# Three loads of x, each cut into transfers of 35, 35, 35, 21 and 2 rows

**Trace summary.** The page is one execution under the profiler, slowest core; times in us unless marked ns, Lnnn a source line. Parts: engine busy times, 40 slices in busy tenths (PEclk is TensorE's granted clock), DMA queues, the critical chain, the costliest instruction groups (busy, mean ns, idle before and its releaser), DMA issues.

```text
span 1326.2 us, 9662 instructions
## 1 busy us (share of the span) xinstructions
PE 1163.2 (88%) x4096; PEld 329.5 (25%) x4096; DVE 1179.2 (89%) x1088; POOL 0.2 (0%) x4
## 2 busy tenths in 40 slices
PE   7999879899799897989889889798988988799990
PEld 2222222222222222222222222222222222132220
DVE  6999979899799897999889888898979998799991
POOL 0000000000000000000000000000000000000000
PEclk9999989999799998999989989899998999999995
DMA  9999999999999999999999999999999999999995
GB/s 387 434 429 432 432 433 430 433 429 433 432 429 434 426 424 432 434 428 427 430 436 431 423 436 424 432 435 429 426 430 435 423 432 429 430 418 429 435 428 233
DMA packets 23659, 562.40 MB, mean 424 GB/s; under 512 B 2624, under 2 KB 2624, under 8 KB 3648
## 3 DMA queue, kind: packets, MB, share of 16 engines
q1 hardware_dynamic: 17856, 520.10, 91.3%
q10 hardware_dynamic: 5760, 41.68, 7.6%
HBM read 41.68 MB, written 520.09 MB: 424 GB/s over the span
## 4 chain that ended last, share of the span: by engine, by line
DVE 47%; DMA 46%; issue 4%; PE 0%; DVEq 0%; ACTq 0%
DVE store_ring L191 42%; DMA out_laid<-store_ring 35%; DMA x_t<-in_x 10%; DVE store_ring L187 5%; DMA w_t<-in_w 1%; PE products L220 0%; DVEq L120 0%; ACTq L159 0%; DVEq L183 0%
## 5 line engine op out<-in xcount | busy, mean ns | idle before, releaser
L220 PE MATMUL products<-x_t,w_t 64*128 64x512 f32 x4096 | 1163.2, 656 | 130.6 <-DVE store_ring L191 102.4
L191 DVE TENSOR_TENSOR store_ring<-products,x_t 128x1024 f32<-128x1024 f32 x960 | 1093.6, 1212 | 114.0 <-DMA out_laid<-store_ring 59.9
L220 PEld LDWEIGHTS products<-x_t,w_t 64*128 64x128 f32 x4096 | 329.5, 191 | 963.5 <-DVE store_ring L191 850.0
L187 DVE TENSOR_TENSOR store_ring<-products,x_t 64x512 f32<-64x512 f32 x128 | 87.8, 686 | 4.6 <-DMA out_laid<-store_ring 2.8
L244 POOL MEMSET const-bfloat16-1.0<- 128x1 bf16 x1 | 0.1, 102 | 0.0
L244 POOL MEMSET const-uint8-127<- 128x1 uint8 x1 | 0.1, 101 | 0.0
L244 POOL MEMSET const-float32-0.0<- 128x1 f32 x1 | 0.1, 99 | 0.2 <-issue 0.2
L244 POOL MEMSET const-float32-1.0<- 128x1 f32 x1 | 0.1, 98 | 0.0
## 6 DMA issues: line engine op xcount, KB each, us to landing
out_laid<-store_ring SPq DMA_DIRECT2D x124, 4096.0 KB, 31.0
x_t<-in_x ACTq DMA_DIRECT2D x32, 1024.0 KB, 17.1
w_t<-in_w ACTq DMA_DIRECT2D x8, 992.0 KB, 21.0
```

Source lines behind the costliest of these rows:

```text
L187: last = nc.vector.tensor_tensor(store_ring[half(h), at:at + COLS], products[half(h), slot, h * COLS:(h + 1) * COLS], x_t[half(h), m, :], ...
L191: last = nc.vector.tensor_tensor(store_ring[:, at:at + 2 * COLS].rearrange("p (q b) -> p q b", q=2), products[:, slot, :].rearrange("p (q ...
L220: last = nc.tensor.matmul(products[:, slot, banks[h] * COLS:(banks[h] + 1) * COLS], w_t[half(h), at:at + P], x_t[half(h), sender // 2, :], ...
```

**Old kernel.**

| what | before |
|---|---|
| median of 3 runs, us (lowest to highest) | 1327.61 (1327.53 to 1327.81) |
| the profiled execution's own time, us | 1328.0 |
| its span from first to last instruction, us | 1326.2 |
| TensorE matmul busy, share of the span | 1163.2 us, 88% |
| VectorE busy, share of the span | 1179.2 us, 89% |
| moved by DMA, mean rate | 562.40 MB, 424 GB/s |
| stores, each from issue to landing (median) | 31.0 us |
| loads of x, each from issue to landing (median) | 17.1 us |
| the last store's issue, from the start of the span | 1297.8 us |

**Reference program.**

```python
xi = x[:, IDX_I, :]                                # x: (4096, 32, 64) float32
xj = x[:, IDX_J, :]                                # all 496 pairs i < j
out = jnp.einsum('bpd,ped->bpe', xi, W) * xj       # W: (496, 64, 64), out: (4096, 496, 64)
```

**Patch.** The first of the four loads (g = 0) of tiles 2, 4 and 6 is issued as five transfers, of rows 0 to 34, 35 to 69, 70 to 104, 105 to 125 and 126 to 127, in place of one of 128 rows. The other 29 loads of x, the loads of the weights and all stores stay as they are. Each transfer adds 16 to the load's semaphore, so the counts that VectorE and TensorE wait for are those of all transfers up to that tile.

```diff
--- before.py
+++ after.py
@@ -137,6 +137,17 @@
         def half(h):
             return slice(h * DIM, (h + 1) * DIM)
 
+        def x_load_rows(t, g):
+
+            if t == 0 or t % 2 or g:
+                return [slice(0, P)]
+            ends = [0, 35, 70, 105, 126, P]
+            return [slice(a, b) for a, b in zip(ends, ends[1:])]
+
+        def x_count(t, g):
+
+            return 16 * sum(len(x_load_rows(u, g)) for u in range(t + 1))
+
         @block.sync
         def _(sp):
             for s in range(STORES):
@@ -156,8 +167,9 @@
             def load_x(t, g):
                 if t:
                     act.wait_ge(step_done, (t - 1) * N_STEPS + load_free[g] + 1)
-                act.dma_start(x_t[:, g * LOAD_SLABS:(g + 1) * LOAD_SLABS, :].rearrange("p m b -> p (m b)"),
-                              x_dram[t, g]).then_inc(x_loaded[g], 16)
+                for r in x_load_rows(t, g):
+                    act.dma_start(x_t[r, g * LOAD_SLABS:(g + 1) * LOAD_SLABS, :].rearrange("p m b -> p (m b)"),
+                                  x_dram[t, g, r]).then_inc(x_loaded[g], 16)
 
             for g in range(LOADS):
                 load_x(0, g)
@@ -178,7 +190,7 @@
                     if q == 0 and s >= STORE_SLOTS:
                         dve.wait_ge(stored[s % STORE_SLOTS], 16 * (s // STORE_SLOTS))
                     while x_seen <= max(slabs_read(step)) // LOAD_SLABS:
-                        dve.wait_ge(x_loaded[x_seen], 16 * (t + 1))
+                        dve.wait_ge(x_loaded[x_seen], x_count(t, x_seen))
                         x_seen += 1
                     dve.wait_ge(step_ready, t * N_STEPS + o + 1)
                     at = (s % STORE_SLOTS * STORE_BLOCKS + q) * COLS
@@ -210,7 +222,7 @@
                         banks = (0, 1)
                         lower, upper = step[1:3]
                     while x_seen <= max(lower, upper) // 2 // LOAD_SLABS:
-                        pe.wait_ge(x_loaded[x_seen], 16 * (t + 1))
+                        pe.wait_ge(x_loaded[x_seen], x_count(t, x_seen))
                         x_seen += 1
                     while t == 0 and w_seen <= w_load_end[o]:
                         pe.wait_ge(w_loaded[w_seen], 16)
```

**Forecast.** It took the transfers, and at the end one late DMA engine, to bound the kernel. That engine would end at 1318.6, engines 0 and 1 at 1320.0, so 6.2 us less: 1321.4 us, range 1317 to 1329.

**Outcome.** New time over old: 1.0068, so slower.

The kernel became slower: 1336.91 us (1336.88 to 1336.97, 4 runs) against 1327.65 us (1327.53 to 1327.81, 4 runs), 9.26 us more; the ratio is 1.0068, 95% interval 1.0056 to 1.0081. The profiled execution took 1336.9 us, with a span of 1335.1 us. (A tile has 128 steps, 120 of two blocks and 8 of one, not the 136 given above; no sum uses that number.)

The account below looks back on a forecast made before the run.

Parts of the forecast that it names:

- The bound: At the kernel's end: the total work of one late DMA engine, alone for the last 16 us, sets the end.
- The shares: In each changed load: equal shares give engines 0 and 1 19 rows, 2 to 6 18, 7 to 15 none.
- The place of the late engine: At the kernel's end: the late engine, if one of 7 to 15, loses 7.6 us and ends at 1318.6.
- The way to the other side: At the kernel's end: a late engine among the first seven adds 9.5 to 10.4 us, about 1337.5 us; slower 0.20.
- Why it is late: In the instruction queue: its 32 packets, some 21 us, are probably the late engine's surplus.

**Why the prediction was wrong.**

The main cause: the change put more rows on the one DMA engine that already finished last. All data goes over sixteen DMA engines. In the kernel before most of them were done some 16 us before the end, and for the last 12 us about one worked alone (a DMA share of 0.08 and less from 1314 us on, of a span of 1326.2 us). Every changed load gave the late engine 18 rows of 8 KB in place of 8, 30 rows more over the three loads. A row packet of 8 KB took 0.309 us (the median of the packet records, before and after), and 30 x 0.309 = 9.27 us; the kernel became 9.26 us slower (7.4 to 10.8 by the interval, so the last digits agree by luck). With the same three loads cut into as many transfers but of 32, 32, 32, 16 and 16 rows, equal on all engines, the kernel took 1328.49 us against 1328.02 us, no difference that can be measured. So the shares cost the time, not the number of transfers.

- **The bound.** The prediction said that the end is set by the total work of one late DMA engine. That held, though it works alone for some 12 us and not for 16: at 1310 to 1312 us the share of 0.19 is still three engines. Cut the other way, with the late engine relieved of 8 rows in all and four others given 26 more each, the kernel took 1325.49 us against 1327.90 us, 2.41 us less for 8 x 0.309 = 2.5.
- **The shares.** It assumed that a transfer goes in equal shares to the first engines, to as many (at most 16) as divide its rows: 35 and 21 to seven, 2 to two. That held in the count of packets: the load queue grew by 42 small ones, one for each engine in a transfer, and 3 x (7 + 7 + 7 + 7 + 2 - 16) is 42. The Trainium skill, page DMA: Bandwidth & Descriptors, section "Why a DMA increments its semaphore by 16 and not by 1", states this rule for transfers issued from SyncE and ScalarE, with the lowest-numbered engines taking the shares; the packet counts of all five kernels with different cuts agree on how many engines share, and the times fit the order.
- **The place of the late engine: the step that failed.** The forecast took the late engine to be one of the nine (7 to 15) that lose 24 rows, so 1321.4 us with a chance of 0.73 for faster. No row of before tells which engine is late: the DMA share of the last windows, 0.04 to 0.08, says that about one is working, not which one. Seven of sixteen places led to a slower kernel, 0.44 if all are alike, and the prediction gave slower 0.20 without a row for it. In fact it is engine 4, counted in the order of shares. A staircase of shares over seven loads, in which engine 4 got 14 rows more, took 4.64 us more (3.1 to 6.5), which excludes 5 and 6; the cut that relieved engine 4 and loaded 0 to 3 made the kernel faster, which excludes 0 to 3; and the change itself, slower, excludes 7 to 15.
- **The way to the other side.** The prediction gave 9.5 to 10.4 us more, about 1337.5 us, for a late engine among the first seven. That is the case that came true: 30 rows more, 9.5 us by its price of 0.315 us for a row, worked out from the load queue's whole share, and 9.27 us by the 0.309 us that a row packet took. The range of 1317 to 1329 us left this case out.
- **Why it is late: a guess that failed too, though no sum rests on it.** The prediction put the surplus down to TensorE's instruction queue, its 32 packets taken as work of the late engine. That engine does depend on TensorE's instructions: 1792 more of them, with no load changed, cost 3.98 us, while VectorE's waits for TensorE did not grow. They made 7 more packets of 16 KB in that queue. The Trainium skill, page Runtime: NRT & Kernel Launch, section "Instruction fetch mechanics", says that instructions are fetched in blocks of 16 KiB, 256 instructions each; 1792 / 256 = 7 agrees. But in the last 130 us, where the packets can be followed engine by engine, the late engine carries none of these packets; in the kernel before, the last three ran on three other engines. It is late because its store packets take longer: 1238.5 ns on average over the last 80 sent while TensorE worked, 1213 ns, the median of all store packets, once TensorE and VectorE were done. With the 1792 instructions more the 1238.5 became 1243.2 ns. At 25.5 ns for each of 992 store packets that is some 25 us over the kernel (an estimate from that last stretch), enough for its lag. What the engine does in this time stays open: no packet record shows it.

The time was lost along the way rather than at the end. The kernel waits for a store's whole count on its semaphore, so for its slowest engine, before VectorE may fill that slot of the store ring again: its waits for stores rose from 62.7 to 71.7 us, by 9.0 of the 9.26 us, while its waits for the loads of x stayed at 41.4 us (41.8 before). How a loss divides between these two waits is not fixed: with the staircase, 4.64 us slower, the waits for stores grew by 1.3 us and those for loads by 2.7 us.

**What to carry to other kernels.**

Where a profile shows all DMA engines busy and a tail in which the share falls to about one sixteenth, one engine may set the end, as here. Its cost is then that engine's sum, not the mean: rows that leave or reach that engine count at their full packet time, rows on the others count nothing until they become last. The row count of a transfer chooses the engines, so an odd cut is a change of shares. Before such a cut is made to lighten the late engine, find which it is, for example with a staircase of shares; a share of the mean can't tell.

**What the runs showed of the hardware.**

- One DMA engine, the late one, moved data more slowly while instructions ran: over the last 80 store packets of 32 KB that it sent while TensorE worked, one took 1238 to 1239 ns on average in the five kernels with the same TensorE instructions and 1243.2 ns with 1792 more. After the last computing it took 1213 ns, the median of all engines. The 1792 instructions cost 3.98 us of the kernel's time.
- Instruction packets do not all run on one DMA engine: the last three of TensorE's queue, of 16 KB, ran on three engines, and each of the 32 took 0.93 us (median).
- Uneven work on other engines is free up to their lead: four engines took 26 rows (8.0 us) more each, and the kernel still became 2.41 us faster.
- The small packets that count on a semaphore are cheap: 192 more of them, and 12 more transfers, in the load queue gave a ratio of 1.0004 (0.9995 to 1.0014).
